# Biases turned by TensorE, and the tiles behind the attention taken one by one

## The diff under test

Biases: b1's parts for u, q and k are loaded as rows on one partition; VectorE reorders the q and k rows, TensorE multiplies each by a one (which turns it onto the partitions), and VectorE copies the columns to b1_col. Before, five DMAs with 4-byte elements wrote b1_col. W1's q and k half is now the first transfer on ScalarE's queue, and ScalarE instead of VectorE reorders it.

Zero rows: GpSimd's memset clears columns 256 to 768 of k_stack; the DMAs that clear the rest of it start at column 768 and are issued behind the first stacks. The head's order of jobs changes.

Tiles: each tile goes through the six jobs alone, the even tile of a chunk at offsets 3 to 17 from the chunk's end, the odd one at 18 to 31. Before, most pairs lay at offsets 4 to 20. The tail still does its two tiles together.

```diff
-    PAIR_BASE = [45, 68, 100, 132, 164, 196, 228]
-    PAIR_JOBS = {0: ("y", 0), 5: ("xqT", 0), 6: ("gate", 0), 7: ("gate", 1), 8: ("up", 0), 9: ("up", 1),
-                 14: ("hqT", 0), 15: ("hqT", 1), 16: ("down", 0)}
+    TAIL = KT - 2
+    EVEN = {"y": 3, "xqT": 7, "gate": 9, "up": 11, "hqT": 15, "down": 17}
+    ODD = {"y": 18, "xqT": 22, "gate": 24, "up": 26, "hqT": 30, "down": 31}
+    TILE_AT = {t: (BEGIN[t // 2 + 1], ODD if t % 2 else EVEN) for t in range(TAIL)}
...
-        HEAD = [("xT", 0, 256, 0), ("k", 0, 256, 1), ("q", 0, 256, 2), ("xT", 256, 512, 3), ("k", 256, 512, 4),
-                ("v", 0, 512, 6), ("xT", 768, 512, 5), ("k", 768, 512, 7), ("xT", 1280, 512, 7),
-                ("xT", 1792, 256, 7)]
+        HEAD = [("xT", 0, 256, 0), ("k", 0, 256, 1), ("q", 0, 256, 2), ("xT", 256, 512, 3), ("xT", 768, 512, 4),
+                ("k", 256, 512, 5), ("xT", 1280, 512, 7), ("xT", 1792, 256, 0), ("v", 0, 512, 6),
+                ("k", 768, 512, 7)]
...
         def _(sp):
             load_x(sp, 0)
+            sp.dma_start(b1_natural[0:1, 0:2 * D], b1[2 * D:4 * D].rearrange("(a n) -> a n", a=1)).then_inc(b1_rows_loaded, 16)
+            sp.dma_start(b1u_row[0:1, 0:D], b1[0:D].rearrange("(a n) -> a n", a=1)).then_inc(b1_rows_loaded, 16)
             load_x(sp, 1)
...
-            sp.wait_ge(k_rest_zeroed, 32)
-            stack(sp, unit_no[("k", 256)])
+            sp.wait_ge(k_early_zeroed, 1)
+            stack(sp, unit_no[("k", 256)])
+            sp.wait_ge(k_rest_zeroed, 32)
             stack(sp, unit_no[("k", 768)])
...
-            zero_rows(pool, k_stack, k_rest_zeroed)
+            pool.memset(k_stack[:, :, :].bitcast(F32)[:, :, 128:384], 0.0).then_inc(k_early_zeroed, 1)
...
             for n in range(2):
                 stack(pool, n, SHARES[n][1], by_pool=True)
+            pool.wait_ge(zero_row_ready, 1)
+            zero_rows(pool, k_stack, 768, k_rest_zeroed)
...
             pe.wait_ge(ident_ready, 1)
+            pe.wait_ge(ones_row_ready, 1)
+            pe.wait_ge(b1_permuted, 1)
+            for i, row in enumerate((b1u_row[0:1, 0:D], b1_permuted_row[0:1, 0:D], b1_permuted_row[0:1, D:2 * D])):
+                last = mm(ps[:, 6, i:i + 1], row, ones_row[0:1, 0:1])
+            last.then_inc(b1_made, 1)
...
-                    pe.wait_ge(xq_ready, 2 * p + 2)
-                    pe.transpose(ps[:, bank, 0:P], ROWS[0].xn[:, 0:D], ident[:, :])
-                    return pe.transpose(ps[:, bank, P:2 * P], ROWS[1].xn[:, 0:D], ident[:, :])
+                    pe.wait_ge(xq_ready, tile + 1)
+                    return pe.transpose(ps[:, bank, 0:P], r.xn[:, 0:D], ident[:, :])
...
-                down_of(ROWS[0], bank, 0)
-                return down_of(ROWS[1], bank, P)
+                return down_of(r, bank, 0)
...
-                load_bias(2, b1k_loaded)
-                act.dma_start(w1_sb[:, 2 * D:4 * D], W1[:, 2 * D:4 * D]).then_inc(w1_kq_loaded, 16)
-                load_bias(1, b1_loaded)
+            act.dma_start(w1_sb[:, 2 * D:4 * D], W1[:, 2 * D:4 * D]).then_inc(w1_kq_loaded, 16)
...
+            act.wait_ge(w1_kq_loaded, 16)
+            permute_w1(1)
             for n, (kind, start, w, bank) in enumerate(HEAD):
...
-            dve.wait_ge(w1_kq_loaded, 16)
-            for i in (1, 0):
-                src = w1_sb[:, (2 + i) * D:(3 + i) * D].rearrange("k (h s d) -> k h d s", h=2, d=HD)
...
+            dve.wait_ge(b1_rows_loaded, 32)
+            for i in range(2):
+                src = b1_natural[0:1, i * D:(i + 1) * D].rearrange("a (h s d) -> a h d s", h=2, d=HD)
+                to = b1_permuted_row[0:1, i * D:(i + 1) * D].rearrange("a (h d s) -> a h d s", h=2, d=HD)
+                last = dve.tensor_copy(to, src)
+            last.then_inc(b1_permuted, 1)
+            dve.wait_ge(b1_made, 1)
+            dve.tensor_copy(b1_col[:, :], ps[:, 6, 0:3]).then_inc(b1_ready, 1)
```

More of the change, by code:

```diff
@@ L87, in build @@
                24: ("q", 1536), 27: ("w2", 0), 29: ("gate", 0), 31: ("up", 0), 33: ("down", 0)}
[L88 to L90 removed]
+    TAIL = KT - 2
+    EVEN = {"y": 3, "xqT": 7, "gate": 9, "up": 11, "hqT": 15, "down": 17}
+    ODD = {"y": 18, "xqT": 22, "gate": 24, "up": 26, "hqT": 30, "down": 31}
+    TILE_AT = {t: (BEGIN[t // 2 + 1], ODD if t % 2 else EVEN) for t in range(TAIL)}
     JOB_AT = {at: (kind, i, None) for at, (kind, i) in PREP_AT.items()}
[L92 to L93 removed]
+    for t, (base, offsets) in TILE_AT.items():
+        JOB_AT |= {base + d: (kind, 0, t) for kind, d in offsets.items()}
     JOBS = [JOB_AT[at] for at in sorted(JOB_AT)]
@@ L96, in build, with chunk_of @@
     job_no = {job: k for k, job in enumerate(JOBS)}
-    ACT_JOBS = [k for k, (kind, i, p) in enumerate(JOBS)
-                if kind in ("k", "q", "v", "u") or (kind == "gate" and p is not None)]
+    ACT_JOBS = [k for k, (kind, i, tile) in enumerate(JOBS)
+                if kind in ("k", "q", "v", "u") or (kind == "gate" and tile is not None)]
     VEC_JOBS = [k for k in range(len(JOBS)) if k not in ACT_JOBS]
[L100 to L104, removed]
+    def chunk_of(tile):
+        return max(c for c in range(len(WIDTHS)) if Q0[c] <= tile * P)
     UNITS = [("k", 0, 256), ("q", 0, 256), ("k", 256, 512), ("k", 768, 512), ("k", 1280, 512), ("k", 1792, 256),
@@ L215, in build, with zero_rows @@
         block = ctx.enter_context(nc.Block())
+        b1_natural, b1_permuted_row, b1u_row = ROWS[1].gate, ROWS[1].magic, ROWS[1].xn
         zero_row = uT[:, 0:S // 2].bitcast(BF16)
-        def zero_rows(eng, to, done):
+        def zero_rows(eng, to, start, done):
             for t in range(TERMS, HD):
-                eng.dma_start(to[t::8, :, 256:S], zero_row[:, 256:S]).then_inc(done, 16)
+                eng.dma_start(to[t::8, :, start:S], zero_row[:, start:S]).then_inc(done, 16)
         def stack(eng, n, chosen=range(TERMS), by_pool=False):
@@ L254, in _ @@
                              b1[D:2 * D].rearrange("(a n) -> a n", a=1)).then_inc(b1v_loaded, 16)
+            load_x(sp, 2)
             sp.dma_start(w1_sb[:, 0:2 * D], W1[:, 0:2 * D]).then_inc(w1_uv_loaded, 16)
-            for n in range(2, len(X_LOADS)):
+            for n in range(3, len(X_LOADS)):
                 load_x(sp, n)
-            with nc.allow_non_contiguous_dma(reason="a bias onto partitions"):
-                sp.dma_start(b1_col[:, 0:1], b1[0:D].rearrange("(p a) -> p a", a=1)).then_inc(b1u_loaded, 16)
             sp.wait_ge(stack_zeroed, 2)
@@ L302, in _, with zero_v @@
             pool.memset(beta_mat[:, :], 1.0).then_inc(consts_ready, 1)
+            pool.memset(uT[:, 0:S // 2], 0.0).then_inc(zero_row_ready, 1)
+            def zero_v(c):
+                pool.memset(v_pad[:, c * TPC:(c + 1) * TPC, :, :], 0.0).then_inc(v_zeroed, 1)
             pool.wait_ge(b1v_loaded, 3 * 16)
@@ L314, in _ @@
                 stack(pool, n, SHARES[n][1], by_pool=True)
+            pool.wait_ge(zero_row_ready, 1)
+            zero_rows(pool, k_stack, 768, k_rest_zeroed)
+            pool.wait_ge(b1v_ready, 1)
+            zero_v(0)
             def pad_v(c):
@@ L351, in _, with rstd @@
             var_no = Count()
-            for p in range(LAST + 1):
-                for which in range(3):
[L354 to L358, removed]
+            def rstd(r, which):
+                pool.wait_ge(var_ready, var_no.next())
+                link(pool.tensor_tensor(r.ve[:, :], r.mv[:, which, 1:2], eps_col[:, :], ALU.add))
+                pool.tensor_tensor(r.rstd[:, which:which + 1], r.ve[:, :], minus_half[:, :],
+                                   ALU.pow).then_inc(rstd_ready, 1)
+            for tile in range(TAIL):
+                for which in range(3):
+                    rstd(ROWS[tile % 2], which)
+            for which in range(3):
+                for r in ROWS:
+                    rstd(r, which)
         @block.tensor
@@ L394, in _ @@
                     if kind == "v":
+                        pe.wait_ge(b1_ready, 1)
                         pe.wait_ge(b1v_ready, 1)
@@ L462, in job @@
             def job(at):
-                kind, i, p = JOB_AT[at]
-                k = job_no[(kind, i, p)]
+                kind, i, tile = JOB_AT[at]
+                k = job_no[(kind, i, tile)]
                 bank = JOB_BANK[k]
@@ L472, in job @@
                     pe.wait_ge(av_taken, STEPS[at - LAG][0])
-                if p is not None:
-                    last = behind(kind, i, p, bank)
+                if tile is not None:
+                    last = behind(kind, tile, bank)
                 elif kind == "u":
@@ L498, in y_of @@
             def y_of(tile, small, off):
-                c = pair_chunk(tile // 2)
+                c = chunk_of(tile)
                 z = zu[:, tile * P - Q0[c]:(tile + 1) * P - Q0[c]]
@@ L514, in down_of, with behind @@
                 return last
-            def behind(kind, i, p, bank):
+            def behind(kind, tile, bank):
+                r = ROWS[tile % 2]
                 if kind == "y":
```

(156 more changed lines are left out.)

33 lines of the change are left out of this document (13 added, 20 removed).

## What the kernel has to compute

```python
x_proj = silu(x @ W1 + b1)                       # b1: 512 values
u, v, q, k = jnp.split(x_proj, 4, axis=-1)
scores = einsum('bqhd,bkhd->bhqk', qh, kh)       # 16 heads x 2048 x 2048
attn = silu(scores) / S
av = einsum('bhqk,bkhd->bqhd', attn, vh)
y = layernorm(av * u, gamma, beta) @ W2 + b2
x = layernorm(x + y)
gate, up = fp4(x) @ fp4(w_gate).T, fp4(x) @ fp4(w_up).T
x = layernorm(x + fp4(silu(gate) * up) @ fp4(w_down).T)
```

## Where the time went without the edit

| | before |
|---|---|
| time, median of 3 | 555.74 us (555.68 to 562.42) |
| time of the profiled execution | 553.78 us |
| its span | 551.9 us |
| ScalarE busy | 494.3 us (90%) |
| TensorE busy | 514.1 us (93%) |
| VectorE busy | 180.2 us (33%) |
| GpSimd busy | 60.6 us (11%) |
| silu of the scores (ScalarE, 512 times) | 478.2 us |
| granted TensorE clock | 1.0 |

### One profiled run, no edit

How to read it: one execution, slowest core, us unless ns; L and a number is a source line. 1 busy time by engine, 2 the same in 40 slices (tenths; PEclk the granted TensorE clock), 3 DMA queues, 4 the chain that set the end, 5 groups by cost and what they waited for, 6 DMA issues and landing times.

```text
span 551.9 us, 15085 instructions
## 1 busy us (share of the span) xinstructions
PE 514.1 (93%) x6586; PEld 227.7 (41%) x6586; DVE 180.2 (33%) x610; ACT 494.3 (90%) x559; POOL 60.6 (11%) x151
## 2 busy tenths in 40 slices
PE   4699999999999999999999999999999999999996
PEld 2344444344443433434343433444343443444343
DVE  3652742043322510452023510452023510442046
ACT  2699999999999999999999999999999999999910
POOL 5840000020120010201020010201010010201021
PEclk9999999999999999999999999999999999999999
DMA  8780240000000000000000000000000000000000
GB/s 171 199 162 17 72 106 11 2 2 1 11 2 2 1 11 2 1 3 11 1 3 1 2 11 1 3 2 12 1 2 1 1 12 1 2 2 11 3 0 11
DMA packets 13993, 12.08 MB, mean 22 GB/s; under 512 B 2019, under 2 KB 13286, under 8 KB 13926
## 3 DMA queue, kind: packets, MB, share of 16 engines
q1 hardware_dynamic: 12790, 9.05, 6.8%
q0 software_dynamic: 704, 1.92, 1.5%
q10 hardware_dynamic: 432, 0.13, 0.2%
HBM read 1.92 MB, written 1.05 MB: 5 GB/s over the span
## 4 chain that ended last, share of the span: by engine, by line
ACT 43%; PE 30%; issue 11%; DVE 8%; POOL 4%; DMA 2%; ACTq 1%; DVEq 0%; POOLq 0%
ACT attn L573 41%; PE ps L363 28%; POOL rstd_a L357 2%; DMA b_col<-in_L_attn_b 2%; POOL rstd_b L357 2%; PE ps L507 1%; POOL ve_a L356 1%; DVE mv_a L745 1%; DVE x_b L748 1%; DVE stats_a L743 1%; DVE amax_a L712 1%; POOL ve_b L356 0%; PE ps L502 0%; ACT feat L573 0%; ACT gate_b L573 0%
## 5 line engine op out<-in xcount | busy, mean ns | idle before, releaser
L573 ACT ACTIVATE attn<-ps 128x1024 f32<-128x1024 f32 x512 | 478.2, 1146 | 18.1 <-PE ps L363 17.9
L363 PE MATMUL ps<-attn,v_pad 128*32 128x256 f32 x4096 | 273.9, 385 | 0.8 <-ACT attn L573 0.5
L363 PE MATMUL ps<-q_stack,k_stack 64*128 64x256 bf16 x2048 | 178.2, 274 | 14.7 <-ACT attn L573 0.9
L363 PEld LDWEIGHTS ps<-attn,v_pad 128*32 128x32 f32 x4096 | 107.1, 109 | 98.9 <-issue 53.4
L363 PEld LDWEIGHTS ps<-q_stack,k_stack 64*128 64x128 bf16 x2048 | 67.4, 94 | 154.0 <-ACT attn L573 115.9
L356 POOL TENSOR_TENSOR ve_a<-mv_a,eps_col 128x1 f32<-128x1 f32 x24 | 4.5, 189 | 466.3 <-DVE mv_a L745 466.3
L739 DVE SCALAR_TENSOR_TENSOR zu<-ps,uT 128x256 f32<-128x256 f32 x8 | 3.4, 423 | 121.5 <-PE ps L363 121.5
L743 DVE BATCH_NORM_STATS2 stats_a<-ps 128x6 f32<-128x128 f32 x8 | 2.4, 300 | 57.6 <-PE ps L363 57.6
L795 DVE TENSOR_TENSOR gate_a<-gate_a,ps 128x352 f32<-128x352 f32 x7 | 3.7, 522 | 50.6 <-PE ps L363 50.6
L363 PE MATMUL ps<-zeros 128*128 128x512 bf16 x75 | 18.3, 396 | 1.2 <-DVE zeros L818 1.2
L363 PE MATMUL ps<-xT,w_qk 128*128 128x512 f32 (+1 forms) x20 | 10.2, 606 | 7.9 <-DVE w_qk L828 5.5
(11 more groups left out here) (152 smaller groups left out, 326.0 us busy)
## 6 DMA issues: line engine op xcount, KB each, us to landing
k_stack<-parts SPq DMA_DIRECT2D x18, 128.0 KB, 3.3
q_stack<-parts SPq DMA_DIRECT2D x18, 128.0 KB, 2.4
k_stack<-uT POOLq DMA_DIRECT2D x2, 448.0 KB, 7.8
q_stack<-uT SPq DMA_DIRECT2D x2, 448.0 KB, 8.2
x_sb<-in_L_attn_x SPq DMA_DIRECT2D x3, 256.0 KB, 6.9
k_stack<-parts SPq DMA_DIRECT2D x10, 64.0 KB, 3.1
q_stack<-parts SPq DMA_DIRECT2D x8, 64.0 KB, 2.0
out<-x_a SPq DMA_DIRECT2D x8, 64.0 KB, 1.5
```

The lines of the kernel that those rows point to most:

```text
L363: return pe.matmul(to, lhsT, rhs, start=start, stop=stop, skip_group_check=True)
L573: return act.activation(to, frm, ACT.Silu, **kw)
```

## Timing with the edit

Faster: a run takes 4.3% less time than it did.

The kernel after the change takes 534.12 us (median of 4, 533.74 to 534.40); the kernel before, timed again beside it, 557.41 us (555.68 to 562.42). The ratio is 0.9568, with a 95% interval of 0.950 to 0.9635: faster by 4.3%. The times of before spread by 7 us and those of after by 0.7 us, so the ratio is less sure than a trace is. One more execution of the kernel before, beside the first four experiments, took 691.44 us at a mean granted clock of 0.669; it counts as a slow run and is in no ratio. From here on the two profiled executions are compared: spans of 551.9 and 532.5 us, 19.4 us apart.

What follows compares the result with a forecast made beforehand. ScalarE's silus were taken to bound the loop, with waits only at a pair's jobs. From 555.7 us, 13 off for the jobs, 4 off for the head and 0.5 added for the tail gave about 539 us, between 531 and 548.

Steps and rivals of the forecast that it cites:

- What bounds the loop: Loop: ScalarE's silus, 0.92 us apart, set the time; it waits for scores only at a pair's jobs, 17.9 us in all.
- How much of them goes: Jobs in the loop: 13 us off, 3 us left for down and the next tile's y at neighbouring steps.
- the 16 us: Loop waits at the jobs before the change: about 2.3 us for a pair, 16 us for seven pairs.
- The lead of TensorE: Loop: TensorE, caught up after each wait, should take most of the waits in its lead over ScalarE; lead not sized.
- Why the jobs cost time before: Loop: 0.36 to 0.40 us for each gate and up job at neighbouring steps, 0.98 us at down for both tiles.
- The head: Before the loop: q near 8.5 us, first scores about 6 us earlier, 2 us given back, so 4 us gained.
- The loss in the first steps: Early loop steps: k's later stacks asked for sooner while transfers crowd the DMA queues; 2 us given back.
- The tail: After the loop: the tail stays, but tile 13 ends at its edge, adding 0.5 us.
- The way to a slower kernel: Loop: late quantisation blocks TensorE at xqT and hqT, 0.7 us at 28 waits, about 559 us; chance of slower 0.03.

Runs made afterwards that it cites:

- the first four experiments: Against the kernel before: head alone 550.36 us; tiles alone 540.61 us; new head, pairs with free steps 536.95 us; whole change with jobs at neighbouring steps 540.37 us.

## Review

### Why the prediction was right, and which terms were off

The prediction said 539 us with 531 to 548, and the kernel took 534.12 us. In the traces the change is worth 19.4 us of span, where the terms summed to 16.5.

**What bounds the loop: right.** ScalarE's silu of the scores sets the time, and in the long stretch of the loop it waited for TensorE only at the jobs behind finished chunks. Before, it waited 17.9 us for scores, 16.2 of them at the seven pairs of tiles and 1.7 before 43 us. After, the profile lists no wait from 40 us to the end of the loop. With the new tile schedule alone on the old head, the loop's long stretch took 431.78 us, against 448.70 before and 431.73 with everything. This is the main cause of the measured outcome: 17.0 of the 19.4 us are the waits at the jobs, and the schedule of the jobs alone removes them.

**How much of them goes: too small.** The prediction counted 16 us of waits at the jobs, took 13 off and left 3 for down and the next tile's y at neighbouring steps. What it left was right: 3.2 us are left, at just these jobs, as delays of 0.04 to 0.22 us too short for the profile's list of waits. The mis-sized term is the 16 us. A silu lasts 1.02 us by itself, but in a run the ends are only 0.917 us apart, so each wait costs its own length and 0.1 us of lost overlap. Counted by the ends of the single silus, whatever they are apart beyond 0.917 us, the jobs cost 20.15 us before (35 waits of 16.2 us in all) and 3.19 us after. The difference is the 17.0 us by which the stretch got shorter.

**The lead of TensorE,** which had not been worked out, says which jobs cost time. Where down was done for both tiles in one job of 1.54 us, at a step with free steps before it, ScalarE waited 0.60 us. Where the gate's matmul was done twice, 1.39 us, it waited 0.45 us. Both leave 0.94 us, or 0.84 us when the lost overlap is counted. A step without a job takes TensorE 1.54 us (167.93 to 169.47 in the trace after) and ScalarE two silus of 0.92, so TensorE wins back 0.3 us in each free step, and a little more where ScalarE has the gate to do. By these two numbers the jobs of one tile in the trace after come out: gate or up is 0.79 us and loses nothing; down is 0.87 us (238.11 to 238.98) and loses 0.04; y right behind it is 0.48 us, 0.2 more than a step wins back, and loses 0.19; and down right behind hqT, another job of 0.48 us, loses 0.22. They also give the 0.98 us of the double down before: 0.60 for the job itself and 0.2 for each of the two hqT jobs at the steps just before it.

**Why the jobs cost time before: half told.** The prediction put the waits on TensorE's work, at neighbouring steps and in the double down. There were two costs. The first is that pile, and with it the double down at 0.98 us. The second is a handover. There is one spare bank, so the next job waits until the result in it is taken, and the taking of a gate is itself queued behind ScalarE's silus. TensorE's timeline before the change shows both such holds of a pair:

```profile
235.65 0.86 PE L363 MATMUL ps<-wgate_t,xqT 128*128 128x352 f32 x2 [0.25 <-ACT gate_a L573]
...
238.31 0.86 PE L363 MATMUL ps<-wup_t,xqT 128*128 128x352 f32 x2 [0.25 <-ACT gate_b L573]
```

There were 14 of them, 3.6 us of TensorE in all, and none after the change. With one tile at a time but its gate and up at neighbouring steps, each up was held 0.30 us by the gate's silu and ScalarE waited 0.36 us at every tile, 5.1 us in all. The page "PSUM — Partial Sum Buffer" of the Trainium skill, section "Engine vs sequencer instructions", says that matmuls start and complete in program order; the trace agrees, as the scores of the next step stand behind the held up job and never pass it. A free step between gate and up cures the second cost and part of the first. With tiles still in pairs but a free step between all their jobs, the waits fell from 16.2 to 5.3 us and the stretch by 13.3 of the 17.0 us. One tile at a time brought the rest.

**The head: 4 us expected, 2.9 measured.** Both parts of the term were off. The start of the scores was put 6 us earlier and came 3.83 us earlier. q's projection was expected near 8.5 us and came at 9.52, since the biases now stand in its way: their rows land at 3.66 us, VectorE reorders them for 1.09 us, TensorE turns them in 1.41 us. Then TensorE had nothing to do for 2.78 us, until q's stack had landed. The loss in the first steps was put at 2 us and on k's stacks; it was 0.93 us, and most of it was TensorE's clock. It fell to half (1.2 GHz) after the idle stretch. With 11 matmuls of zeros in that stretch it stayed at 2.4 GHz, the loss was 0.36 us (4.16 us earlier at the first scores, 3.80 at the last projection) and the span was 0.9 us shorter. The page "TensorE: Matmul & The Clock Gate" of the Trainium skill, section "Part 1: The HAM clock gate (the 'warmup' mystery)", says that the throttled state is the default and activity releases it; the granted clock here, 1.00 with zeros and 0.50 without, agrees.

**The tail: right.** 0.5 us was added for tile 13 at its edge; the stretch grew by 0.47 us.

**The way to a slower kernel did not come.** It had the quantisation of one tile hardly quicker than that of two, so that TensorE would block at xqT. From its first to its last instruction on VectorE the chain took 8.4 us for a pair before (160.33 to 168.76) and 6.3 us for a tile after; the timeline of VectorE after the change, first and last line of a tile:

```profile
152.85 0.30 DVE L760 BATCH_NORM_STATS2 stats_a<-ps 128x6 f32<-128x128 f32 x1 [3.44 <-PE ps L377]
...
158.85 0.29 DVE L742 TENSOR_TENSOR xn_a<-xn_a,scale_a 128x128 f32<-128x128 f32 x1
```

The transpose that reads it starts at 159.59 us without a wait. Before, TensorE did wait there for the second tile's quantisation, 1.7 us at seven pairs. With the tiles in pairs and free steps between their jobs it once waited 0.94 us, and ScalarE 0.41 us. So the way was real for pairs, and a tile by itself, 6.3 us in the 7.4 us of four steps, escapes it.

**The measured times.** The medians differ by 23.3 us, more than the 19.4 us of the traces: the kernel before took 555.68 to 562.42 us, and its profiled execution, at 553.78 us, was quicker than all of these. One thing that can cost it time is its head: in the run with the old head and the new tiles, the early part lost 3.55 us with the clock at half in places. The rest is open, as no trace of a slower one was taken: two later executions of before, of 563.45 and 562.14 us, have a mean granted clock of 1.00, so a fall of the clock later in the kernel does not explain them.

### What to carry to other kernels

Where side jobs share an engine with the stream that feeds the bottleneck, work out two numbers from the trace: the lead that the engine has when a job starts, and what it wins back in each step. Here a job below the lead was free, and one above it cost just the excess; so cut and space the jobs by these numbers before looking for less work. Count what is lost by the ends of the bottleneck's instructions and not by the listed waits, which here missed the lost overlap of each wait and every delay of about 0.1 us. With one spare buffer for such jobs, also leave the taker of the last result the time to reach it, since an engine that works in order holds everything behind the job that is not ready.

### What the runs showed that was not expected

- The lead came out the same to 0.01 us, 0.94 us without and 0.84 with the lost overlap, from two jobs of different kind and size (1.54 us with a wait of 0.60; 1.39 us with 0.45).
- A list of waits can be empty where 3.2 us are lost: the ends of the silus are 1.11 and 1.14 us apart in place of 0.917 at seven places each, with idle times of 0.09 and 0.12 us.
- TensorE's clock fell to half after 2.78 us without work in the head, even though it had been busy for most of the 6 us before, and the next matmuls took 1.04 and 2.08 us in place of 0.61 and 1.13.
- A copy of 128 numbers on one partition is not cheap: reordering two bias rows on VectorE took 1.09 us, and turning three rows on TensorE 1.41 us.
